# Loading a routed tile's expert number once, ahead of a step's transposes, in a two-layer transformer kernel

## The chip, the cores and the metric

The kernel runs on one core of one Trainium2 chip. The metric is the time of one execution on the device, in microseconds (us). The core has five engines that run their own instruction streams and meet through semaphores: TensorE (PE in the rows; PEld are its weight loads), VectorE (DVE), ScalarE (ACT), GpSimd (POOL) and SyncE (SP, which here issues DMAs). Each engine has a sequencer, which reads the stream, executes register instructions, waits and branches itself and hands the rest to the engine.

## The reference

32 sequences of 128 tokens go through an embedding MLP, an attention layer, a mixture of experts, a second attention layer with quantised keys and values, and a quantised feed-forward layer; the hidden width is 256. The change touches the mixture of experts alone:

```python
scores = softmax(xt @ gate_w.T)                    # 8 experts
_, idx = top_k(scores + gate_bias, 2)
weights = take_along_axis(scores, idx, axis=1)
for e in range(8):
    gate_e = sum(where(idx == e, weights, 0.0), axis=1)
    h = silu(xt @ w1[e].T) * (xt @ w3[e].T)
    y = y + gate_e[:, None] * (h @ w2[e].T)
z = silu(xt @ sw1.T) * (xt @ sw3.T) @ sw2.T        # two shared experts
return y + z
```

## The kernel before

Tokens are routed, not masked. Each token is written twice to a DRAM buffer `placed_x`, at places sorted by expert and padded so that each tile of 128 rows belongs to one expert; there are NT = 72 such tiles. Which expert a tile belongs to is known only at run time, so a row of 72 integers, `tile_expert`, lies in SBUF, and TensorE's sequencer loads the tile's number into a register (`value_load`) and forms with it the address of the weights. A `value_load` is three sequencer instructions: the load (TENSOR_LOAD), a register instruction (FUSED_REGOPS) and a range check (SEQ_ASSERT). In the order listings the last two are "ISA x2".

The products are made in three parts (high by high, high by low, low by high), to keep single precision, and each part takes its weights from a register address, so further FUSED_REGOPS and ALU instructions stand between the matmuls of L994 to L996 (up) and L1009 to L1011 (down).

The tiles go through a software pipeline written by hand, one `tile_step(j)` per tile on each engine:
- TensorE: transposes the incoming tile j+3 (`tile_turn`, L974), transposes the hidden tile j (`hidden_turn`, L981), up products of tile j+2 (`tile_up`, L984 to L997), down products of tile j (`tile_down`, L999 to L1012).
- ACT: copies the hidden transposes to `ehT_hi` (L1274), the input transposes to `exT_hi` (L1268), the result of tile j-1 to `ey` (L1281), and takes tanh of the up product (L1287).
- DVE: `ehT_lo` (L1741), which increments the semaphore hT that the down products wait for; `exT_lo` (L1735), which increments xT for the up products; the gated product `eact` and `eh` (L1727, L1730).
- SP: stores `ey` of tile j to `placed_y` (L411) and loads `ex` of a tile five further on (L408), as its two buffers come free.

Every wait goes through `seen` (L302); where an instruction has several, all but one become instructions of their own on the sequencer (EVENT_SEMAPHORE, line L302). For the first eight tiles the products also wait for the low parts of the weights, which POOL makes (L560, L562). The routed tiles come after the shared experts and before the second attention layer, which starts only when all 72 tiles are through; nothing else runs beside them.

Of the kernel before, what the change touches and what calls it, by code (L numbers as in the profile page):

```python
# [39 lines left out]
def build(nc, x_t, codebook_t, tok_w1, tok_b1, tok_w2, tok_b2,  # L40
# [6 lines left out]
    E = gate_wt.shape[1]  # L47
# [15 lines left out]
    NT = TOP * SEQ + E  # L63
# [7 lines left out]
    with ExitStack() as ctx:  # L71
        def sb(name, shape, dt=F32, at=None):
            return (at or ctx).enter_context(nc.sbuf_tensor(name, shape, dt))
# [34 lines left out]
        tile_expert = sb("tile_expert", [1, NT], I32)  # L108
# [189 lines left out]
        def seen(eng, s, i, k=1, per=1, n=SEQ):  # L298

            if not 0 <= i < n:  # L300
                return
            eng.wait_ge(s, i * per + k)  # L302

        def has(i, n=SEQ):
            return 0 <= i < n
# [5 lines left out]
        def pair(i):  # L311

            return i // 2
# [301 lines left out]
        def _(pe):  # L615
# [353 lines left out]
            def tile_turn(j, b):  # L969
                if has(j, NT):  # L970
                    pe.wait_ge(tile_in[b], pair(j) * 16 + (32 if b == 0 else 16))
                    seen(pe, T["xT"], j - 1, 1, 1, NT)
                    for k in range(KD):
                        mm = pe.transpose(PS[:, 2, k * P:(k + 1) * P], ex[:, b, k * P:(k + 1) * P], ident[:])  # L974
                    mm.then_inc(T["xT_psum"], 1)

            def hidden_turn(j, b):
                if has(j, NT):
                    seen(pe, T["h"], j, 1, 1, NT)
                    for k in range(KI):  # L980
                        mm = pe.transpose(PS[:, 3, k * P:(k + 1) * P], eh[:, b, k * P:(k + 1) * P], ident[:])  # L981
                    mm.then_inc(T["hT_psum"], 1)

            def tile_up(j, b):  # L984
                if has(j, NT):

                    e = pe.value_load(tile_expert[0:1, j:j + 1], min_val=0, max_val=E - 1)
                    if j < E:
                        pe.wait_ge(w_lo, 2 * NS + 2 * j + 1)
                    seen(pe, T["xT"], j, 1, 1, NT)  # L990
                    for k in range(KD):
                        hi = w13_hi[:, bass.ds(e, 1), k, :].rearrange("p a n -> p (a n)")
                        lo = w13_lo[:, bass.ds(e, 1), k, :].rearrange("p a n -> p (a n)")
                        pe.matmul(PS[:, b], exT_hi[:, b, k, :], hi, start=(k == 0), stop=False)  # L994
                        pe.matmul(PS[:, b], exT_hi[:, b, k, :], lo, start=False, stop=False)  # L995
                        mm = pe.matmul(PS[:, b], exT_lo[:, b, k, :], hi, start=False, stop=(k == KD - 1))  # L996
                    mm.then_inc(T["up_psum"], 1)  # L997

            def tile_down(j, b):  # L999
                if has(j, NT):  # L1000
                    e = pe.value_load(tile_expert[0:1, j:j + 1], min_val=0, max_val=E - 1)
                    if j < E:
                        pe.wait_ge(w_lo, 2 * NS + 2 * j + 2)
                    seen(pe, T["hT"], j, 1, 1, NT)
                    seen(pe, T["y"], j - 2, 1, 1, NT)
                    for k in range(KI):
                        hi = w2_hi[:, bass.ds(e, 1), k, :].rearrange("p a n -> p (a n)")
                        lo = w2_lo[:, bass.ds(e, 1), k, :].rearrange("p a n -> p (a n)")
                        pe.matmul(PS[:, 4 + b, 0:D], ehT_hi[:, k, :], hi, start=(k == 0), stop=False)  # L1009
                        pe.matmul(PS[:, 4 + b, 0:D], ehT_hi[:, k, :], lo, start=False, stop=False)  # L1010
                        mm = pe.matmul(PS[:, 4 + b, 0:D], ehT_lo[:, k, :], hi, start=False, stop=(k == KI - 1))  # L1011
                    mm.then_inc(T["down_psum"], 1)  # L1012

            def tile_step(j, b):
                tile_turn(j + 3, 1 - b)
                hidden_turn(j, b)
                tile_up(j + 2, b)
                tile_down(j, b)

            pe.wait_ge(M["routed"], 1)  # L1020
            skewed(pe, tile_step, NT, 3, 2)

            attention(1)
# [870 lines left out]
```

## Time and profile before

| | us |
|---|---|
| median of 3 runs | 1291.09 |
| lowest and highest | 1290.94, 1292.54 |
| the profiled execution, its own time | 1290.51 |
| its span, first to last instruction | 1288.5 |
| PE busy in the span | 1171.9 (91%) |
| PE weight loads busy | 909.2 (71%) |
| DVE, ACT, POOL busy | 873.9, 693.5, 451.8 |
| first expert number loaded at, last at | 613.8, 812.5 |

All rows are of one profiled execution, with times from the start of its span. Matmuls overlap each other and their weight loads, so the starts say more than the durations: the distance from one matmul's start to the next's is what it costs. Instructions of the sequencer are not counted as busy; they are seen only when a source line is asked for, and their start is printed to a tenth. Where a hundredth is needed, a very short stretch was asked: an instruction shown there was running in it, so its end is known, and its duration gives the start.

### The profile page before, as it was taken

What the parts mean: (1) busy time and instruction counts of PE and PEld (TensorE: products, weight loads), DVE (VectorE), ACT (ScalarE), POOL (GpSimd) and SP (SyncE); (2) the same over time, 40 slices, a digit from 0 to 9 for tenths busy, and PEclk for the clock granted to TensorE, in tenths of its full rate; (3) what the DMA queues carried; (4) which work ended last, traced back from release to release, by engine and by line L of the source; (5) the groups of instructions that cost most, each with busy time, mean ns of one, the idle gap of its engine ahead of it and who ended that gap; (6) DMA issues with size and microseconds to landing.
All of it is one profiled execution on the core that took longest, in us unless ns stands there. A gap on an engine that the chain in (4) does not pass through costs nothing.

```text
span 1288.5 us, 27171 instructions
## 1 busy us (share of the span) xinstructions
PE 1171.9 (91%) x10098; PEld 909.2 (71%) x10098; DVE 873.9 (68%) x1603; ACT 693.5 (54%) x1322; POOL 451.8 (35%) x587
## 2 busy tenths in 40 slices
PE   7899967999999879998999999489999999868887
PEld 4566546777777468887788888368888888636565
DVE  1441116899998484455465555479999999669997
ACT  2122317888887322324444444257776777646665
POOL 0100012223321117735400000456655654156674
PEclk9899988999999999999899999789999999989999
DMA  7332134445661014210233333201011010001001
GB/s 257 114 115 111 74 120 151 161 136 177 199 208 30 2 58 147 100 56 7 72 99 99 99 96 99 73 27 35 27 33 35 27 34 10 2 1 34 30 32 38
DMA packets 64334, 103.92 MB, mean 81 GB/s; under 512 B 9105, under 2 KB 47681, under 8 KB 63697
## 3 DMA queue, kind: packets, MB, share of 16 engines
q1 hardware_dynamic: 50800, 58.14, 13.7%
q0 software_dynamic: 13408, 44.05, 10.8%
q8 instruction: 85, 1.39, 0.4%
q14 instruction: 41, 0.33, 0.1%
HBM read 60.22 MB, written 41.94 MB: 79 GB/s over the span
## 4 chain that ended last, share of the span: by engine, by line
PE 70%; POOL 8%; issue 7%; ACT 6%; DVE 5%; SPq 2%; DMA 1%; POOLq 0%; ACTq 0%; DVEq 0%
PE banks L819 7%; PE banks L827 5%; PE banks L777 4%; PE banks L861 4%; PE banks L848 4%; PE banks L651 4%; PE banks L994 3%; PE banks L642 3%; POOL fpq L602 3%; PE banks L996 3%; PE banks L995 3%; PE banks L836 2%; PE banks L674 2%; PE banks L925 2%; PE banks L924 2%
## 5 line engine op out<-in xcount | busy, mean ns | idle before, releaser
L1489 DVE TENSOR_REDUCE rmax<-banks 128x16 f32<-128x2048 f32 x64 | 146.6, 2291 | 57.5 <-PE banks L777 57.5
L819 PE MATMUL banks<-ident,prob 128*128 128x128 f32 x1024 | 140.0, 280 | 15.3 <-ACT prob L1136 11.7
L1136 ACT COPY prob<-banks 128x512 f32<-128x512 f32 x256 | 138.0, 592 | 19.6 <-PE banks L819 19.1
L1496 DVE TENSOR_TENSOR prob<-banks,rmax 128x2048 f32<-128x2048 f32 x64 | 146.4, 2287 | 1.1
L512 POOL DMA_INDIRECT yrow<-placed_y,place x64 | 63.5, 992 | 207.7 <-DMA placed_y<-ey 191.8
L819 PEld LDWEIGHTS banks<-ident,prob 128*128 128x128 f32 x1024 | 112.8, 142 | 29.3 <-ACT prob L1136 18.8
L1163 ACT ACTIVATE prob<-prob 128x2048 f32<-128x2048 f32 x64 | 122.7, 1917 | 18.9 <-DVE prob L1496 18.9
L556 POOL DMA_INDIRECT placed_x<-mxn,place x64 | 63.7, 996 | 46.2 <-DVE tile_expert L1668 27.0
L465 POOL DMA_INDIRECT record<-qkv_table,idx x32 | 30.5, 953 | 139.6 <-PE banks L848 125.7
L497 POOL TENSOR_SCALAR k_pair<-kv,minus_z,half_s 128x256 f32<-128x256 f32 x64 | 38.4, 606 | 110.8 <-DVE kv L1515 110.8
L777 PE MATMUL banks<-k_pair,qT 32*128 32x256 f32 x1024 | 72.4, 401 | 0.0
L1249 ACT ACTIVATE hid<-banks 128x512 f32<-128x512 f32 x32 | 19.1, 598 | 98.6 <-PE banks L925 87.7
L1727 DVE SCALAR_TENSOR_TENSOR eact<-etanh,banks 128x256 f32<-128x256 f32 x72 | 30.3, 421 | 59.8 <-ACT etanh L1287 59.8
L861 PE MATMUL banks<-wout,oT 128*128 128x256 f32 x256 | 69.1, 392 | 0.9 <-ACT oT L1130 0.9
L1113 ACT ACTIVATE thid<-banks,tb 128x512 f32<-128x512 f32 x32 | 22.0, 687 | 85.3 <-PE banks L642 85.3
L827 PE MATMUL banks<-xT,wqkv 128*128 128x128 f32 x512 | 65.8, 284 | 1.4 <-ACT xT L1124 1.4
L642 PE MATMUL banks<-resid,tw 128*128 128x512 f32 x128 | 60.7, 634 | 7.1 <-DMA tb<-in_tok_b 7.1
L1052 PE MATMUL banks<-wgu_q,fxT 128*128 128x512 bf16 x256 | 64.8, 387 | 1.8 <-ACT fxT L1314 0.8
L994 PE MATMUL banks<-w_hi,exT_hi 128*128 x144 | 64.8, 450 | 1.4 <-POOL w_lo L562 0.5
L827 PEld LDWEIGHTS banks<-xT,wqkv 128*128 128x128 f32 x512 | 62.7, 200 | 2.3 <-ACT xT L1124 2.3
L651 PE MATMUL banks<-tw,thid 128*128 128x256 f32 x256 | 56.4, 380 | 1.8 <-DVE trow L1382 1.1
L996 PE MATMUL banks<-w_hi,exT_lo 128*128 x144 | 57.6, 400 | 0.0
(232 smaller groups left out, 3022.9 us busy)
## 6 DMA issues: line engine op xcount, KB each, us to landing
placed_x<-zeros SPq DMA_DIRECT2D x8, 1152.0 KB
ex<-placed_x SPq DMA_DIRECT2D x72, 128.0 KB, 2.2
placed_y<-ey SPq DMA_DIRECT2D x72, 128.0 KB, 1.7
qkv_table<-trec SPq DMA_DIRECT2D x16, 512.0 KB, 2.6
w_sb<-in_w SPq DMA_DIRECT2D x10, 512.0 KB, 5.2
wst<-in_w_gu POOLq DMA_DIRECT2D x4, 1024.0 KB, 6.0
out<-resid SPq DMA_DIRECT2D x32, 128.0 KB, 1.7
w_sb<-in_w SPq DMA_DIRECT2D x10, 256.0 KB, 4.3
```

Of the source, the lines that this page charges most:

```text
L642: mm = pe.matmul(PS[:, n % 2], tw1[:, k, m * P:(m + 1) * P], cb[:, k, t * 512:(t + 1) * 512], start=(k == 0), stop=(k == KD - 1))
L651: mm = pe.matmul(PS[:, 2 + n % 2, 0:D], thid[:, k, r * P:(r + 1) * P], tw2[:, k, :], start=(k == 0), stop=(k == KH - 1))
L777: mm = pe.matmul(PS[:, n, kb * 2 * P:(kb + 1) * 2 * P], qT[rows, b, kb, :], k_pair[rows, b, kb].rearrange("p e k -> p (e k)"), start=False ...
L819: mm = pe.transpose(PS[:, 4 + r % 2, c * P:(c + 1) * P], prob[:, b, 4 * r + c, :], ident[:])
L827: mm = pe.matmul(PS[:, 6, n * P:(n + 1) * P], wqkv[layer][:, k, n * P:(n + 1) * P], xT[:, k, :], start=(k == 0), stop=(k == KD - 1))
L861: mm = pe.matmul(PS[:, 6 - layer, 0:D], oT[:, k, :], wout[layer][:, k, :], start=(k == 0), stop=(k == KD - 1))
L994: pe.matmul(PS[:, b], exT_hi[:, b, k, :], hi, start=(k == 0), stop=False)
L996: mm = pe.matmul(PS[:, b], exT_lo[:, b, k, :], hi, start=False, stop=(k == KD - 1))
L1136: nc.scalar.copy(prob[:, b, 4 * r:4 * r + 4, :].rearrange("p a n -> p (a n)"), PS[:, 4 + r % 2, :]).then_inc(a["pT"], 1)
L1163: nc.scalar.activation(v, v, ACT.Exp).then_inc(a["prob"], 1)
L1489: dve.tensor_reduce(rmax[:], sc, AX.X, ALU.max).then_inc(a["rmax"], 1)
L1496: dve.tensor_tensor(prob[:, b], sc, spread(rmax[:], P), ALU.subtract).then_inc(a["shifted"], 1)
```

## The change

A tile's number is loaded once instead of twice. `tile_step` loads the number of tile j+2 ahead of its transposes into one of three registers, by j+2 modulo 3; `tile_up(j+2)` uses it in the same step, `tile_down(j+2)` two steps later. The loads inside `tile_up` and `tile_down` are gone. Matmuls, waits and all other engines' streams stay as they are.

```diff
--- before.py
+++ after.py
@@ -983,8 +983,7 @@
 
             def tile_up(j, b):
                 if has(j, NT):
-
-                    e = pe.value_load(tile_expert[0:1, j:j + 1], min_val=0, max_val=E - 1)
+                    e = expert[j % 3]
                     if j < E:
                         pe.wait_ge(w_lo, 2 * NS + 2 * j + 1)
                     seen(pe, T["xT"], j, 1, 1, NT)
@@ -998,7 +997,7 @@
 
             def tile_down(j, b):
                 if has(j, NT):
-                    e = pe.value_load(tile_expert[0:1, j:j + 1], min_val=0, max_val=E - 1)
+                    e = expert[j % 3]
                     if j < E:
                         pe.wait_ge(w_lo, 2 * NS + 2 * j + 2)
                     seen(pe, T["hT"], j, 1, 1, NT)
@@ -1011,7 +1010,11 @@
                         mm = pe.matmul(PS[:, 4 + b, 0:D], ehT_lo[:, k, :], hi, start=False, stop=(k == KI - 1))
                     mm.then_inc(T["down_psum"], 1)
 
+            expert = [None, None, None]
+
             def tile_step(j, b):
+                if has(j + 2, NT):
+                    expert[(j + 2) % 3] = pe.value_load(tile_expert[0:1, j + 2:j + 3], min_val=0, max_val=E - 1)
                 tile_turn(j + 3, 1 - b)
                 hidden_turn(j, b)
                 tile_up(j + 2, b)
```

TensorE's stream in the middle of the pipeline, from the last down product of a step (L1011, now L1010) to the first up product (L994, now L993). Before:

```order
L1011 MATMUL banks<-w_hi,ehT_lo 128x256
L974 MATMUL banks<-ident,ex 128x128 [waits t_xT,tile_loaded0]
L974 MATMUL banks<-ident,ex 128x128
L981 MATMUL banks<-ident,eh 128x128 [waits t_h]
L981 MATMUL banks<-ident,eh 128x128
L987 TENSOR_LOAD tile_expert
L987 ISA x2
L994 ISA [waits t_xT]
L994 MATMUL banks<-w_hi,exT_hi 128x512
```

Now:

```order
L1010 MATMUL banks<-w_hi,ehT_lo 128x256
L1017 TENSOR_LOAD tile_expert
L1017 ISA x2
L974 MATMUL banks<-ident,ex 128x128 [waits t_xT,tile_loaded0]
L974 MATMUL banks<-ident,ex 128x128
L981 MATMUL banks<-ident,eh 128x128 [waits t_h]
L981 MATMUL banks<-ident,eh 128x128
L993 ISA [waits t_xT]
L993 MATMUL banks<-w_hi,exT_hi 128x512
```

The load and its two followers have moved over four transposes and the waits of the first of them, and stand directly behind the down products.

The same stream from the last up product of a step (L996, now L995) to the first down product, with the wait for hT. Before:

```order
L996 MATMUL banks<-w_hi,exT_lo 128x512
L1001 TENSOR_LOAD tile_expert
L1001 ISA x2
L1009 ISA [waits t_y,t_hT]
L1009 MATMUL banks<-w_hi,ehT_hi 128x256
L1010 REGISTER_ALU
```

Now:

```order
L995 MATMUL banks<-w_hi,exT_lo 128x512
L1008 ISA [waits t_y,t_hT]
L1008 MATMUL banks<-w_hi,ehT_hi 128x256
L1009 REGISTER_ALU
L1009 MATMUL banks<-w_lo,ehT_hi 128x256
```

Here the load and its two followers are gone; the wait for hT and y stands directly behind the up products.

## Rows read from the trace of the kernel before

**Rows 1.** windows view, one stretch: busy us (x instructions) by engine, PEclk, DMA, GB/s.

```profile
627.89:803.68 175.79, 175.23 (x1041) 149.62 (x1041) 103.56 (x260) 84.99 (x260) 0.00 (x0) 1.00 0.32 98
```

**Rows 2.** source view of L994, 627.89 to 803.60: ns min/median/max, first and last start.

```profile
L994 PEld LDWEIGHTS banks<-w_hi,exT_hi x130: 186/187/190, 627.9 to 801.7; 128*128 128x128 f32 x130
...
L994 PEldq FUSED_REGOPS  x130: 46/46/46, 628.0 to 803.6; - x130
```

**Rows 3.** timeline, TensorE weight loads: start us, us, engine, line.

```profile
627.89 0.19 PEld L994 LDWEIGHTS banks<-w_hi,exT_hi 128*128 128x128 f32 x1 [0.22 <-issue]
...
803.68 0.19 PEld L994 LDWEIGHTS banks<-w_hi,exT_hi 128*128 128x128 f32 x1
```

**Rows 4.** timeline of a short step, 643.9 to 647.1.

```profile
644.16 0.38 PE L974 MATMUL banks<-ident,ex 128*128 128x128 f32 x2
...
644.49 0.19 PEld L994 LDWEIGHTS banks<-w_hi,exT_hi 128*128 128x128 f32 x1
...
645.20 0.42 DVE L1741 TENSOR_TENSOR ehT_lo<-banks,ehT_hi 128x256 fp32r<-128x256 f32 x1 [0.27 <-ACT ehT_hi L1274]
...
645.75 0.32 SPq L411 DMA_DIRECT2D placed_y<-ey  x1
...
646.72 0.38 PE L974 MATMUL banks<-ident,ex 128*128 128x128 f32 x2
```

**Rows 5.** timeline of a long step, 700.1 to 703.6.

```profile
700.18 0.38 PE L974 MATMUL banks<-ident,ex 128*128 128x128 f32 x2
...
701.22 0.42 DVE L1741 TENSOR_TENSOR ehT_lo<-banks,ehT_hi 128x256 fp32r<-128x256 f32 x1 [0.25 <-ACT ehT_hi L1274]
...
701.77 0.32 SPq L411 DMA_DIRECT2D placed_y<-ey  x1
...
702.92 0.38 PE L974 MATMUL banks<-ident,ex 128*128 128x128 f32 x2
...
703.42 0.19 PEld L994 LDWEIGHTS banks<-w_hi,exT_hi 128*128 128x128 f32 x1
```

**Rows 6.** source view of L987, whole span; PEldq is TensorE's sequencer.

```profile
L987 PEldq TENSOR_LOAD <-tile_expert x72: 296/437/553, 613.8 to 807.9; - x72
L987 PEldq FUSED_REGOPS  x72: 151/151/165, 614.3 to 808.2; - x72
L987 PEldq SEQ_ASSERT  x72: 18/18/24, 614.6 to 808.4; - x72
```

**Rows 7.** source view of L1001, whole span.

```profile
L1001 PEldq TENSOR_LOAD <-tile_expert x72: 296/301/549, 621.8 to 812.5; - x72
```

**Rows 8.** source view of L987, stretch 702.98 to 702.99.

```profile
L987 PEldq TENSOR_LOAD <-tile_expert x1: 541/541/541, 702.4 to 702.4; - x1
```

**Rows 9.** source view of L987, stretch 646.55 to 646.56.

```profile
L987 PEldq TENSOR_LOAD <-tile_expert x1: 301/301/301, 646.3 to 646.3; - x1
```

**Rows 10.** source view of L302 (the waits), sequencer of TensorE, 702.36 to 702.37.

```profile
L302 PEldq EVENT_SEMAPHORE  x1: 51/51/51, 702.3 to 702.3; - x1
```

**Rows 11.** timeline of one of the last steps, 811.2 to 812.2.

```profile
811.61 0.42 DVE L1741 TENSOR_TENSOR ehT_lo<-banks,ehT_hi 128x256 fp32r<-128x256 f32 x1
...
811.88 0.32 SPq L411 DMA_DIRECT2D placed_y<-ey  x1
```

**Rows 12.** source view of L1001, stretch 813.09 to 813.095.

```profile
L1001 PEldq TENSOR_LOAD <-tile_expert x1: 549/549/549, 812.5 to 812.5; - x1
```

**Rows 13.** timeline of a step whose transposes found TensorE idle, 640.9 to 642.3.

```profile
641.11 0.20 PEld L974 LDWEIGHTS banks<-ident,ex 128*128 128x128 f32 x2
...
641.38 0.38 PE L981 MATMUL banks<-ident,eh 128*128 128x128 f32 x2
...
641.94 0.19 PEld L994 LDWEIGHTS banks<-w_hi,exT_hi 128*128 128x128 f32 x1 [0.42 <-issue]
```

**Rows 14.** source view of L987, stretch 641.40 to 641.41.

```profile
L987 PEldq TENSOR_LOAD <-tile_expert x1: 297/297/297, 641.1 to 641.1; - x1
```

**Rows 15.** timeline of the third step, 620.1 to 621.8.

```profile
621.40 0.19 PEld L994 LDWEIGHTS banks<-w_hi,exT_hi 128*128 128x128 f32 x1 [0.43 <-issue]
```

## The prediction

> **What bounds the kernel now.** I read the windows view first, to find the stretch the change can touch: the routed tiles. From the first load of an expert number to the last product they take about 200 us of 1288.5. Between 627.89 and 803.68 us TensorE shows matmuls in all but half a microsecond, at a granted clock of 1.00 [rows 1]. That looks like an engine with nothing to give. The step length says otherwise. The first weight load of the up product, L994, appears 130 times in that stretch, two per step, so 65 steps, and the first and the last edge are at 627.89 and 803.68 [rows 2, 3]: 175.79 / 65 = 2.704 us a step.
>
> Then I read single steps in the timeline. In one step the transposes of L974 start at 644.16 and again at 646.72, 2.56 us later; the first weights of L994 load 0.33 behind them, so that they overlap the last transpose [rows 4]. This is TensorE's own time for a step. In another step it is 700.18 to 702.92, 2.74 us, and the weights of L994 come 0.50 behind the transposes instead of 0.33 [rows 5]. So the idle time is short, before L994, and in most steps only. Its releaser is "issue", the engine's own sequencer, and what stands there is the load of the expert number.
>
> The rows of the sequencer show the price. A load at L987 takes 296 to 553 ns, median 437; behind it a register instruction of 151 and a range check of 18 [rows 6]. The same load at L1001, between up and down products, has a median of 301 [rows 7]. In the step at 702.92 the load at L987 took 541 and was still running at 702.98, so it began at 702.44 and ended at 702.98 or 702.99; L994's weights came 0.44 later, at 703.42 [rows 5, 8].
>
> **What holds the load back.** The sequencer executes in order and stops at the register instruction of a down product until hT, the DVE result of L1741, is there. In the short step L1741 ends at 645.20 + 0.42 = 645.62 and the load of L987 begins at 646.26 (301 ns, still running at 646.55) [rows 4, 9]: 0.64 later. In the long step L1741 ends at 701.64 and the load begins at 702.44, 0.80 later [rows 5, 8]. The 0.16 more is the load of L1001 with its two followers, which had kept the sequencer past the arrival of hT.
>
> **The change, part by part.**
>
> The load at L1001 goes, 72 times. It frees about 0.65 us of the sequencer in each step: 0.30, 0.15 and 0.02 by the rows, the rest gaps. But the next instruction waits for hT, and so only the 0.16 by which it was late is gained, in the long steps. The sequencer waits out the rest.
>
> The load of L987 moves ahead of the transposes. Before, the engine had the down products and four transposes to work off while the load ran; now it has the down products only, and the transposes are issued behind the load, its register instruction, its check and their semaphore wait. So a new loop has to be added up, from one step's transposes to the next:
> - Transposes to the end of L1741: 700.18 to 701.64, and 644.16 to 645.62 [rows 4, 5]: 1.46. The path is L981, the copy on ACT, L1741, none of which changes.
> - End of L1741 to the start of the load. One place of the old kernel has this order already, a down product followed by a load with no semaphore wait between them: L1741 ends at 812.03, the load of L1001 was running at 813.09 and took 549, so it began at 812.54 [rows 11, 12]: 0.51.
> - The load: 0.30, the price of L1001 and of the short step. Bounds: 0.296 and 0.553.
> - Load's end to the weights of the transposes. L994 came 0.44 behind it; there the last piece was a register instruction of 46 ns, here it is a semaphore wait of 51 [rows 2, 8, 10]. I take 0.42. At 641 it was 0.53: load 641.11 and 297 ns, weights at 641.94 [rows 13, 14]. For such steps I add 0.03 on average.
> - Weights that could not be loaded ahead: at 641.11 those of L974 began with an idle engine and L981's matmul followed at 641.38, 0.27 later instead of 0.22 [rows 13]: 0.06.
>
> Sum: 1.46 + 0.51 + 0.30 + 0.42 + 0.03 + 0.06 = 2.78 us, against 2.56 for the engine. The loop wins, the idle place moves from L994 to L974, and at L994 there is none, since its registers are ready while the transposes run. Against 2.704 that is 0.076 more in each of 65 steps: 4.9 us.
>
> **Why 0.30 for the load.** Its duration follows its distance from the store of ey, L411 on SP. Distance 0.51 (645.75 to 646.26): 301 ns. Distance 0.67 (701.77 to 702.44): 541. Distance 0.66 (811.88 to 812.54): 549, at L1001, which is otherwise 301 [rows 4, 5, 7 to 9, 11, 12]. The store comes 0.13 behind the end of L1741 (701.77, 701.64), since both hang on ACT's copies; the new load 0.51 behind it. Distance 0.38: ahead of the slow zone, though no row is nearer than 0.51.
>
> **Small ends.** At 621.40 L994 waited 0.43 for the issue, after transposes that had themselves waited [rows 15]; the load now lies in that earlier wait, 0.3 us gained once. The first eight tiles have one more semaphore instruction behind hT, at 0.1 each in four or five steps, 0.4 lost; the two cancel. The last two steps have no load any more, and those at L1001 there ran while the sequencer was waiting for hT. What DMAs do is the same, each later with its step; TensorE's transposes get later by 0.08 a step and the loads of ex hang on them, with a step to spare. The clock stayed at 1.00 through idle places of this size [rows 1], so I cost it at nothing. Before 613 and after 816 us nothing is touched, and what follows waits for the last tile, so the difference reaches the end whole.
>
> The profiled execution took 1290.51 us: 1290.5 + 4.9 = 1295.4. The median of the runs is 0.6 higher, 1291.09; I give 1296.0.
>
> **Rivals.**
>
> *The load is free ahead of the transposes.* If transposes were issued while the load runs, or if the sequencer got to the load before hT, both loads' cost would be gone and steps would be the engine's, 2.56: 65 x -0.14 = -9, that is 1282. For it: the short steps exist, and TensorE's queue holds a stretch of down products. Against it: L1741 to load never takes less than 0.51 in the rows, and a semaphore wait stands between the load and the transposes. The Trainium skill speaks for this rival: "Advanced Engine Details and Errata", Sequencer Loop, says that other engine instructions can be read and queued while the microcode executes one; its Engine Queue Depths give TensorE 64 entries. By that rule the load would cost nothing and the time would be 1282; no row tests it, as what follows a load in the old kernel needs its register. I give this rival 0.12.
>
> *The load lands in the slow zone.* If the store's effect reaches down to a distance of 0.38, or the load's start slides, it takes 0.55: the loop is 3.03, 65 x 0.33 = +21, 1312. Chance 0.10.
>
> *The loop has no jitter of its own and the old mean is overrated by the start.* 2.704 to 2.74 a step: 0 to +2.4 us, 1291.1 to 1293.5. Chance 0.14; it decides if the extra 0.03 and half of the 0.06 are hidden.
>
> *The forecast*, 2.74 to 2.84 a step, 1293.5 to 1300: 0.64.
>
> **Chances and range.** A measurement of this kernel can tell 0.2%, 2.6 us, from no change. Faster: the first rival, 0.12. Same: the third and a little of the forecast's lower edge, 0.16. Slower: the rest, 0.72. The range 1289 to 1304 holds the third rival, the forecast and slow loads in a third of the steps; it leaves out the first and most of the second.
>
> **What would show it.** The step length from L994 to L994 becomes 2.78 and even, where before it alternated between 2.56 and 2.74. Idle time "issue" moves to the weights of L974, some 0.2 us in nearly every step, and vanishes at L994. The loads are 72, near 300 ns, and begin 0.51 after L1741 ends. Steps at 2.56: the first rival, and then weights of L974 load while the load of the number runs. Loads near 550: the second. If DVE's L1741 is not what the down product waits for, or if the transposes go out less than 0.35 after the load's end, the sum is wrong.

## The result and the profile after

The changed kernel is slower: 1296.76 us in the median of 6 runs (1295.77 to 1297.59), the kernel before 1291.01 (6 runs, 1287.96 to 1292.54); the ratio is 1.0053, with a 95% interval of 1.0039 to 1.0068. The forecast was 1296.0.

The profiled execution took 1296.84 us, 6.3 more than that of before, and its span is 1294.9. The head of its page shows almost nothing of it: PE is busy 91% as before, weight loads 70% instead of 71%.

```profile
span 1294.9 us, 26939 instructions
...
PE 1173.1 (91%) x10082; PEld 908.4 (70%) x10098; DVE 874.0 (67%) x1603; ACT 693.5 (54%) x1322; POOL 451.8 (35%) x587
```

The stretch of [rows 1], asked again of the changed kernel, shows that the same time now holds less work: 1005 matmuls instead of 1041, and 4.5 us without one instead of half a microsecond. The clock is 1.00 in both.

```profile
627.89:803.68 175.79, 171.29 (x1005) 143.59 (x1004) 100.04 (x251) 81.80 (x252) 0.00 (x0) 1.00 0.31 95
```

The edges of the steps are the first weight loads of the up product, L993 now, two such loads a tile. [rows 3] ran from the fifth tile, at 627.89, to the seventieth, at 803.68. The same two tiles stand at 625.99 and 808.41 now, so a step takes 182.42 / 65 = 2.806 us, where [rows 3] gave 2.704. That is 6.6 us in 65 steps.

```profile
625.99 0.19 PEld L993 LDWEIGHTS banks<-w_hi,exT_hi 128*128 128x128 f32 x1
...
808.41 0.19 PEld L993 LDWEIGHTS banks<-w_hi,exT_hi 128*128 128x128 f32 x1
```

The span is 6.4 longer, and the rest of the account is this. The fifth tile comes 1.9 us earlier than before (625.99 against 627.89). Of that, 0.43 is there already at the first transposes of L974, ahead of everything that the change touches (611.85 against 612.28), and is scatter between two executions; 1.5 is gained in the first four tiles. Behind the seventieth tile, 0.5 is lost up to the start of the last down product (820.32 against 815.06), and 1.15 behind it, where nothing was changed. So the routed tiles themselves cost -1.5 + 6.6 + 0.5 = 5.6 us, and the medians differ by 5.75.

The gain in the first tiles is a load that now runs while TensorE waits for its transposes. At the first tile the up product's weights came 1.15 behind those of the second pair of L974 (613.70 to 614.85); now they come 0.25 behind:

```profile
614.85 0.29 PEld L994 LDWEIGHTS banks<-w_hi,exT_hi 128*128 128x128 f32 x1 [0.92 <-issue]
```

```profile
613.27 0.26 PEld L974 LDWEIGHTS banks<-ident,ex 128*128 128x128 f32 x2 [1.22 <-issue]
613.52 0.32 PEld L993 LDWEIGHTS banks<-w_hi,exT_hi 128*128 128x128 f32 x1
```

(the first line is the kernel before, the two others the changed one).

One step of the changed kernel in the timeline, to be laid beside [rows 5]. L1744 is the DVE instruction that was L1741, L1017 the load, L974 and L981 the transposes:

```profile
699.93 0.42 DVE L1744 TENSOR_TENSOR ehT_lo<-banks,ehT_hi 128x256 fp32r<-128x256 f32 x1 [0.49 <-ACT ehT_hi L1277]
...
700.48 0.32 SPq L411 DMA_DIRECT2D placed_y<-ey  x1
...
701.59 0.20 PEld L974 LDWEIGHTS banks<-ident,ex 128*128 128x128 f32 x2 [0.20 <-issue]
701.62 0.41 PE L974 MATMUL banks<-ident,ex 128*128 128x128 f32 x2
...
701.87 0.38 PE L981 MATMUL banks<-ident,eh 128*128 128x128 f32 x2
701.98 0.19 PEld L993 LDWEIGHTS banks<-w_hi,exT_hi 128*128 128x128 f32 x1
...
702.69 0.42 DVE L1744 TENSOR_TENSOR ehT_lo<-banks,ehT_hi 128x256 fp32r<-128x256 f32 x1 [0.49 <-ACT ehT_hi L1277]
```

The source view of L1017, first for the few thousandths at the end of this load, then for all loads from 627 to 805 us (minimum, median and maximum in ns):

```profile
L1017 PEldq TENSOR_LOAD <-tile_expert x1: 300/300/300, 700.9 to 700.9; - x1
...
L1017 PEldq TENSOR_LOAD <-tile_expert x64: 296/302/414, 627.7 to 804.5; - x64
```

L1744 ends at 700.35 or 700.36; the load begins at 700.87, 0.51 behind it; it takes 0.300; the weights of L974 come at 701.59, 0.42 behind its end; and L1744 ends again at 703.11. The step is 2.76. The distance from the store of ey to the load is 0.39. In the kernel before, the source view of L987 over the same stretch reads:

```profile
L987 PEldq TENSOR_LOAD <-tile_expert x66: 297/443/553, 626.9 to 802.9; - x66
```

So the median fell from 443 to 302, and the loads of the changed kernel are fast ones.

The table of waits from 627.9 to 803.7 us (waiting engine and line, what it waited for: us in total, times, longest) shows where the idle time went. [rows 13, 15] showed it at L994; now it stands at L974, in 62 of 63 steps, 0.25 us each, and none is left at L993.

```profile
PEld banks L974 <- issue: 15.4, 62, 0.5
...
PEld banks L974 <- DMA ex<-placed_x: 0.4, 1, 0.4
```

### The profile page after: what moved, and what is told of

Same layout as the page of the kernel before. It is cut to its first block, busy times and chain, and to the rows that moved or that the text cites. A ratio compares the mean times of both kernels' runs of the same rounds, so it can differ in the third digit from the quotient of the medians.

```text
span 1294.9 us, 26939 instructions
## 1 busy us (share of the span) xinstructions
PE 1173.1 (91%) x10082; PEld 908.4 (70%) x10098; DVE 874.0 (67%) x1603; ACT 693.5 (54%) x1322; POOL 451.8 (35%) x587
## 4 chain that ended last, share of the span: by engine, by line
PE 70%; POOL 8%; issue 7%; ACT 6%; DVE 5%; DMA 2%; SPq 2%; POOLq 0%; ACTq 0%; DVEq 0%
PE banks L819 7%; PE banks L827 5%; PE banks L777 4%; PE banks L861 4%; PE banks L848 4%; PE banks L651 4%; PE banks L642 3%; POOL fpq L602 3%; PE banks L995 3%; PE banks L994 3%; PE banks L993 2%; PE banks L836 2%; PE banks L974 2%; PE banks L674 2%; PE banks L925 2%
## 5 line engine op out<-in xcount | busy, mean ns | idle before, releaser
L1277 ACT CAST ehT_hi<-banks 128x256 fp32r<-128x256 f32 x72 | 26.9, 373 | 73.9 <-PE banks L981 73.9
L1055 PE MATMUL banks<-wgu_q,fxT 128*128 128x512 bf16 x240 | 61.4, 387 | 2.9 <-ACT fxT L1317 1.2
L993 PE MATMUL banks<-w_hi,exT_hi 128*128 x144 | 63.2, 439 | 0.0
```

## The experiments

Ten kernels, each against the kernel before on the same chip. The ten were spread over three chips, so two of them are better compared by their ratios than by their medians. Each ratio is to the kernel before, with its 95% interval. Line numbers shift by a few from kernel to kernel; the names do not.

### One load, at the old place

```diff
 tile_turn(j + 3, 1 - b)
 hidden_turn(j, b)
+if has(j + 2, NT):
+    expert[(j + 2) % 3] = pe.value_load(tile_expert[0:1, j + 2:j + 3], ...)
 tile_up(j + 2, b)      # uses expert[(j + 2) % 3]
 tile_down(j, b)        # uses expert[j % 3]
```

> One load per tile, kept in three registers as in the change, but at its old place between the transposes and the up products. My theory (what costs is the load between the end of L1741 and the transposes; what the old kernel lost was the second load that made the first one late and so slow): load 0.64 us after L1741 ends and 0.51 after the store of ey, so 0.30 long; weights of the up product 0.64 + 0.30 + 0.44 = 1.38 behind L1741, where TensorE wants them 2.56 + 0.33 - 1.46 = 1.43 behind it; steps of 2.56 to 2.60, so 65 x -0.12 = -8 us against the kernel before, about 1283. Rival, that loads cost the same wherever they stand and the change is slower for what it does with registers: as the changed kernel, about 1297. Rival, that one load less gives nothing: 1291.

Measured: 1285.88 us, 0.9959 (0.9945 to 0.9973). So it is the place that costs, not the registers: the half of the change that takes a load away is a gain of 5 to 6 us. It is less than the 8 expected, and the loads show why. Their median is 304 ns, but some still reach 556, by the source view of the load:

```profile
L1019 PEldq TENSOR_LOAD <-tile_expert x67: 297/304/556, 627.7 to 802.9; - x67
```

and its table of waits still has 18 steps that wait at L993, where the kernel before had 32 at that place:

```profile
PEld banks L994 <- issue: 6.9, 32, 0.4
```

```profile
PEld banks L993 <- issue: 5.1, 18, 0.4
```

(the first of these lines is the kernel before, the second this one).

### One load, behind the up products

```diff
 tile_turn(j + 3, 1 - b)
 hidden_turn(j, b)
 tile_up(j + 2, b)
+if has(j + 3, NT):
+    expert[(j + 3) % 4] = pe.value_load(tile_expert[0:1, j + 3:j + 4], ...)
 tile_down(j, b)
```

> One load per tile, behind the up products and ahead of the wait for hT, for the tile after next's up product (tile j+3, four registers). The sequencer waits there for hT anyway. My theory: the load and its two followers, 0.53 with gaps, fit into the wait, nothing stands any more between L1741 and the transposes or the up products, steps are TensorE's own 2.56: 65 x -0.144 = -9 us against the kernel before, about 1282. Rival, that the sequencer's total work decides (same number of instructions as in the change): 1297. Rival, that holding registers costs: 1297 or more.

Measured: 1281.63 us, 0.9928 (0.9915 to 0.9941). The stream has exactly as many instructions as the changed kernel's, and is 15 us faster. The loads are 301 in the median and 312 at most. No transposes and no up product wait for the issue any more; what is left of TensorE's waits is three at L1008 and six for a late ex. The source view of the load and the table of waits:

```profile
L1020 PEldq TENSOR_LOAD <-tile_expert x65: 297/301/312, 628.7 to 794.1; - x65
```

```profile
PEld banks L1008 <- issue: 2.7, 3, 1.2
PEld banks L974 <- DMA ex<-placed_x: 2.5, 6, 0.8
```

### The move alone, with two loads

```diff
 # the changed kernel, but in tile_down
-e = expert[j % 3]
+e = pe.value_load(tile_expert[0:1, j:j + 1], ...)
```

> The move alone: the load for the up products stands ahead of the transposes, as in the change, and the down products still load the number again. My theory: the second load fits into the sequencer's wait for hT (it reaches that wait about 0.35 before hT even with the load), so the step is that of the changed kernel, 2.78 to 2.81: 1296 to 1298. Rival, that the second load's removal had given back 0.16 per step and so hidden a larger loss of the move: 65 x 0.16 = 10 more, 1307.

Measured: 1296.26 us, 1.0038 (1.0022 to 1.0053), which is the changed kernel within the scatter. Once the first load stands ahead of the transposes, the second one costs nothing: it fits into the wait for hT. Its table of waits has the same line as the changed kernel's, 14.8 us in 60 steps.

```profile
PEld banks L974 <- issue: 14.8, 60, 0.6
```

With the two runs above this makes a square. Two loads, old place: 1291. One load, old place: 1286. Two loads, moved: 1296. One load, moved: 1297. Taking the load away is worth 5 at the old place and nothing at the new one.

### Two loads ahead of the transposes

```diff
 expert[(j + 2) % 3] = pe.value_load(tile_expert[0:1, j + 2:j + 3], ...)
+again[(j + 2) % 3] = pe.value_load(tile_expert[0:1, j + 2:j + 3], ...)
 tile_turn(j + 3, 1 - b)
```

(`tile_down` uses `again`.)

> Both loads of a tile stand ahead of the transposes, in six registers. My theory: the new place lies wholly on the loop, so a second load with its two followers and their gaps costs its full 0.30 + 0.15 + 0.02 + gaps of 0.18 = 0.65 us a step: 65 to 70 x 0.65 = 42 to 45 us over the changed kernel, about 1340. Rival, that the load is partly hidden behind the down products and the step is set by something else: less than half of that, 1297 to 1318.

Measured: 1340.65 us, 1.0382 (1.0367 to 1.0398): 43.9 over the changed kernel, 0.64 for each of some 68 steps. The timeline of DVE shows one step, by L1746, the same instruction again: 3.40 us from one to the next.

```profile
700.33 0.42 DVE L1746 TENSOR_TENSOR ehT_lo<-banks,ehT_hi 128x256 fp32r<-128x256 f32 x1 [1.20 <-ACT ehT_hi L1279]
...
703.73 0.42 DVE L1746 TENSOR_TENSOR ehT_lo<-banks,ehT_hi 128x256 fp32r<-128x256 f32 x1 [1.12 <-ACT ehT_hi L1279]
```

The new place lies wholly on the loop. A load there costs all that the sequencer spends on it: 0.30 for the load, 0.15 and 0.02 for its followers, the rest gaps.

### The hidden transposes first

The changed kernel with its load where it is, ahead of all transposes:

```diff
-tile_turn(j + 3, 1 - b)
 hidden_turn(j, b)
+tile_turn(j + 3, 1 - b)
 tile_up(j + 2, b)
```

> The changed kernel (one load, ahead of the transposes) with the two pairs of transposes in the other order: hidden tile first, incoming tile second. The load is as long and where it was. My theory (the loop from the hidden transposes over L1741, the load and back to the hidden transposes): the loop is shorter by one pair of transposes, 0.22, and by the semaphore instruction that belongs to the incoming tile, 0.08: 2.76 - 0.30 = 2.46, below TensorE's own 2.56; steps 2.56 to 2.60, about 1283, though the load is still ahead of all transposes. Rival, that a load ahead of the transposes costs its length whatever their order: 1296.8.

Measured: 1279.52 us, 0.9898 (0.9884 to 0.9913). This is the sharpest of the tests. Nothing is taken away and no load is moved, two pairs of transposes change places, and the changed kernel gets 17 us faster by the medians, 1.5% by the ratios. Only the transposes of the hidden tile lie on the loop over L1744; with them in front the loop is below TensorE's own step. How much of that is the pair of transposes and how much the semaphore instruction that went behind them, this run does not tell. It came out faster than the 1283 expected, which took TensorE's own step from a single one, 2.56. In the source view 134 weight loads of L993 start between 628.3 and 796.8, which are 66 steps and the 0.57 between the two loads of the last, so the mean step is (168.5 - 0.57) / 66 = 2.54. The windows view of 640 to 700 us shows matmuls throughout.

```profile
L993 PEld LDWEIGHTS banks<-w_hi,exT_hi x134: 186/188/190, 628.3 to 796.8; 128*128 128x128 f32 x134
```

```profile
640.00:700.00 60.00, 60.00 (x380) 53.80 (x379) 37.47 (x94) 30.73 (x94) 0.00 (x0) 1.00 0.35 105
```

### The store later, in the kernel before

```diff
 # SP, tile_step of the kernel before
 seen(sp, T["y"], j, 1, 1, NT)
+seen(sp, T["up_psum"], j + 3, 1, 1, NT)
 sp.dma_start(tile_rows(placed_y, j), ey[:, b, :])
```

> The kernel before (two loads, old places), and SP holds the store of ey until the up product of the same TensorE step is through, some 0.6 us later. Nothing on TensorE is changed. My theory (a load is slow when it begins 0.55 to 0.95 us behind such a store; slow loads make the long steps): the loads at L987 stand at a distance near 0 or over 1.5 and take 0.30, the sequencer's cycle falls below TensorE's own step, steps are 2.56 to 2.60: 1291 - 7 to 9, 1282 to 1285. Rival, that the load at L987 is slow for what surrounds it on TensorE (a full queue) and the store is only a bystander: durations stay near 0.44 in the median, 1291.

Measured: 1292.42 us, 1.0003 (0.9993 to 1.0012). By its time the expectation failed. By its loads it held: in the source view the median at L988 (L987 before) fell from 443 to 300.

```profile
L988 PEldq TENSOR_LOAD <-tile_expert x66: 295/300/519, 627.4 to 804.5; - x66
```

What was gained there was lost to a new wait: on SP the fetch of ex stands behind the store, so it came later too, and by the table of waits TensorE now waited for ex.

```profile
PEld banks L975 <- DMA ex<-placed_x: 4.3, 6, 1.1
PE banks L975 <- DMA ex<-placed_x: 3.1, 4, 0.9
```

The time lost is larger than this wait. From the fifth to the seventieth tile ten steps take 3.0 to 4.0 us, which is 9 us more than ten of 2.55; some of them wait for ex, and in some the up product, L995 here, waits for the issue as well:

```profile
PEld banks L995 <- issue: 4.4, 11, 0.6
```

How the 9 us divide between the two was not tried.

### One load, and the store later

The same edit on the kernel with one load at the old place.

> One load at the old place and the store held back as in the run beside it. My theory: the slow loads that were left with one load (some reached 0.55, 1285.9 us) go too, and only TensorE's own step is left, as with the load behind the up products: 1281 to 1283. Rival, that those came from something else: 1286.

Measured: 1290.05 us, 0.9989 (0.9978 to 1.0000), slower than without the edit. The loads are fast here too, 300 in the median, but its table has the same new wait, and as much idle time at the up product (5.1 us, 17 times) as without the edit:

```profile
PEld banks L975 <- DMA ex<-placed_x: 4.8, 7, 1.3
PE banks L975 <- DMA ex<-placed_x: 3.2, 6, 1.1
```

Both expectations failed by their times: neither had counted what stands behind the store in SP's queue. So the delayed store had to be tried without the delayed fetch.

### The fetch first, alone and with the store later

In both, SP fetches ex ahead of the store, in the kernel before; in the second the store is also held back:

```diff
 # SP, tile_step, behind the fetch of tile j+5
-seen(sp, T["y"], j, 1, 1, NT)
-sp.dma_start(tile_rows(placed_y, j), ey[:, b, :])
+seen(sp, T["y"], j - 1, 1, 1, NT)
+seen(sp, T["up_psum"], j + 2, 1, 1, NT)     # the second kernel alone
+sp.dma_start(tile_rows(placed_y, j - 1), ey[:, 1 - b, :])
```

> The kernel before, with SP's two DMAs of a step in the other order: the fetch of ex, whose buffer is free early in a step, no longer stands behind the store of ey, which is where it was; the store's time does not change. Control for the run beside it. My theory: the loads of the expert number stay as slow as they were (0.67 behind the store in long steps, median near 0.44); only the few steps in which TensorE waited for ex get shorter: 1288 to 1291. Rival, that the fetch, not the store, is what slows a load that follows 0.3 behind it: loads of 0.30 and 1282 to 1285.

> As the control beside it, and the store of ey is held until the step's up product is through, as in the run old_store_later, where this made every load 0.30 but made the fetch behind the store late. Here the fetch is not behind it. My theory: slow loads were the cause of the old kernel's long steps, so they are gone, and nothing takes their place: steps 2.56 to 2.60, 1282 to 1285. Rival, that the old kernel's step was long for the two loads themselves and the store mattered little: within 2 us of the control.

Measured: the fetch first alone 1288.82 us, 0.9987 (0.9976 to 0.9999); with the store later 1282.19 us, 0.9942 (0.9928 to 0.9957). The source view and the table of waits of the first show loads as slow as ever, 494 in the median, though the fetch had moved, and 35 steps that wait at L994:

```profile
L987 PEldq TENSOR_LOAD <-tile_expert x66: 302/494/555, 627.1 to 803.8; - x66
```

```profile
PEld banks L994 <- issue: 6.4, 35, 0.3
```

In the second, the source view shows loads of 301 that never take over 310, and the table of waits has no entry for the up product, L995 here, any more:

```profile
L988 PEldq TENSOR_LOAD <-tile_expert x67: 296/301/310, 627.3 to 796.8; - x67
```

Nor is it the distance from the end of the DVE instruction: loads of this kernel that begin 0.75 to 0.79 us behind it take 0.30, where those of the kernel before took 0.54 to 0.55. So it is the time of the store, not of the fetch, that makes a load slow, and the slow loads were what made the kernel before slower than TensorE's own step. With both its loads, at their old places, it runs in 1282.

### Both together

The version with the hidden transposes first, and the fetch first on SP.

> The version with the hidden transposes first (1279.5 us) and the fetch of ex ahead of the store. My theory: its steps are already TensorE's own, 2.55 on average; it can only gain in the few steps with a late ex: 1277.5 to 1280. Rival, that the earlier fetch collides with the load of the number: 1283 or more.

Measured: 1278.05 us, 0.9904 (0.9888 to 0.9920). It is within the expected 1277.5 to 1280, and its interval overlaps that of the version without the fetch first, so a gain of the fetch first over 1279.52 is not shown. Both beat the kernel before by 1% and, by the ratios, the changed one by 1.5%.

## Why the prediction was right, and where its terms were off

The direction and the mechanism came out as forecast, and the time, 1296.8 for 1296.0, is closer than its terms. The steps were to cost 4.9 us and cost 6.6; the small ends were to cancel and gained 1.0. That the two errors pull against each other is luck. By its own steps:

- **The loop.** 1.46 + 0.51 + 0.30 + 0.42 + 0.06 = 2.75 for a step without jitter. The step shown above is 2.76, with 0.51, 0.300 and 0.42 in their places. Two loads ahead (0.64 more a step) and the hidden transposes first (the loop shorter than TensorE's step) show that it is this loop.
- **The jitter** was put at 0.03 and was nearly 0.06: 2.806 a step instead of 2.78, 1.7 us in 65 steps. It was sized from the gap behind the load alone. Over the 61 loads from 640 to 811 us that gap is 0.445 in the mean (0.42 at the least), as forecast, but the start behind L1744 scatters too, 0.525 in the mean, and the first tiles' steps are longer by their extra semaphore instruction.
- **The small ends** were said to cancel. They did not. The prediction saw that the load of the third tile would lie in an earlier wait and put the gain at 0.3. It did not see that the same holds for the first tile, where it is 0.9 (1.15 to 0.25); by the third tile it is 1.4, by the fifth 1.5. At the end 0.5 was lost, where the prediction had nothing.
- **The steps of the kernel before** were said to alternate between 2.56 and 2.74. They do not: of the 65 steps 14 are at most 2.60, and the others run up to 3.04. The mean of 2.704, which the sum used, is right. The steps of the changed kernel are more even, 2.75 to 3.07 with a median of 2.79, but not all 2.78.
- **The load of 0.30** by its distance to the store: the distance was forecast as 0.38 and is 0.39, the median 302. The second rival (1312) did not come.
- **The second load's removal gains only what hT allows.** The prediction gave it 0.16 in a long step of the old kernel and no term in the new loop. The square of four runs shows that it is worth nothing there.
- **The first rival** (1282) fell in the changed kernel, and its time is what the other places reach. It leaned on the Trainium skill, "Advanced Engine Details and Errata", Sequencer Loop: other engine instructions can be read and queued while the microcode executes one. No row of before could test it. The kernel with the hidden transposes first can, since there the transposes behind the load have no semaphore instruction ahead of them. The source view shows the load still running at 754.97, with 300 ns, so it ends by 754.99; the timeline of the weight loads shows L981's at 755.32, at least 0.33 behind. The loads of the down product before it follow each other by 0.12, this one follows the last of them by 0.17: it was late. What it reads, eh, had been ready for over 1.6 us, and the last of the load's two followers, the range check, was still running at 755.26: the weights came 0.05 behind its end. In none of the 62 steps from 640 to 811 us do they come sooner than 0.33 behind the load. So the trace does not agree with the rule, taken as the prediction took it, for this kind of instruction.

```profile
L1017 PEldq TENSOR_LOAD <-tile_expert x1: 300/300/300, 754.7 to 754.7; - x1
...
L1017 PEldq SEQ_ASSERT  x1: 18/18/18, 755.2 to 755.2; - x1
...
755.03 0.19 PEld L1009 LDWEIGHTS banks<-w_lo,ehT_hi 128*128 128x128 f32 x1
755.15 0.19 PEld L1010 LDWEIGHTS banks<-w_hi,ehT_lo 128*128 128x128 f32 x1
755.32 0.21 PEld L981 LDWEIGHTS banks<-ident,eh 128*128 128x128 f32 x2
```

- **The third rival** (no measurable difference) fell: the interval of the ratio begins at 1.0039.

What the prediction did not see is on the other side of the comparison. It took the old kernel's mean of 2.704 as given. The experiments show that this was no property of two loads but of slow loads: with the store elsewhere the same two loads give 1282. The change removed the slow loads too (443 to 302 in the median), and lost more than that by the place.

## What to carry to other kernels

In this kernel an instruction that only the sequencer executes cost nothing where the sequencer waited anyway, and its whole length behind the last wait ahead of the work that closes a loop, as long as that loop was longer than the engine's own step. Before moving such an instruction, find the semaphore that the sequencer stops at, and try it ahead of that wait, not behind it. When an engine looks busy throughout and its steps vary in length, measure its shortest step: the difference may be there to be had, here 1%. And where one of two queued transfers is delayed for a test, look at what stands behind it in its queue.

## What the runs showed of the hardware

A register load from SBUF by TensorE's sequencer takes about 0.30 us when undisturbed; with its two followers and the gaps it is 0.64, by the run with two loads ahead. It takes up to 0.556 some time after a DMA store of 128 KB from SBUF to DRAM is issued: 0.54 to 0.55 when it begins 0.66 to 0.67 us behind the store, 0.30 at a distance of 0.39 or 0.51. The length follows from the distance: in the kernel before all 45 loads that begin 0.64 to 0.90 behind the store end 1.19 to 1.23 behind it. That is 0.67 + 0.54 = 1.21 in [rows 5, 8], and 0.90 + 0.32 = 1.22 for the load at 713.57:

```profile
712.67 0.32 SPq L411 DMA_DIRECT2D placed_y<-ey  x1
...
L987 PEldq TENSOR_LOAD <-tile_expert x1: 320/320/320, 713.6 to 713.6; - x1
```

Loads that begin at most 0.54 behind it, or over 0.94, take at most 318 ns. So a load that begins in that stretch seems to be held until about 1.2 us behind the store's issue. A fetch in the other direction is not the cause: moving it left the loads at 494 in the median, moving the store brought them to 301. Which part of the store disturbs the load was not tried.

Transposes behind such a load are not started early: at the least 0.33 us behind its end.

A fetch held back by some 0.6 us, behind a store, made TensorE wait 4.3 to 4.8 us for its weights in six or seven steps of 65; the ten longest steps of each of these two kernels are 9 us longer than TensorE's own.
